# Second layer of a four-layer graph kernel: order of the value products, home of the low half of h, place of the turn

**Profiler page.** One profiled execution on the slowest core, in us unless ns is written; L12 is line 12 of the kernel. 1 busy time (PEld: TensorE's weight loads), 2 busy tenths in 40 slices (PEclk: granted clock), 3 DMA queues, 4 the chain that ended last, 5 costly groups with the idle time before them and its releaser, 6 DMA issues.

```text
span 848.1 us, 18684 instructions
## 1 busy us (share of the span) xinstructions
PE 758.9 (89%) x6577; PEld 654.0 (77%) x6577; DVE 673.4 (79%) x1330; ACT 522.9 (62%) x806; POOL 592.9 (70%) x464
## 2 busy tenths in 40 slices
PE   5899999999699999999999999998877888878997
PEld 5888888888577777777777777776766777767997
DVE  4777767677888888888988888887788888888994
ACT  3644555444577767677676777676566666555562
POOL 2523232232599899988889998998488888779873
PEclk9999999999999999999999999999999999897999
DMA  6441000000000000000000000000000000001233
GB/s 213 150 142 31 0 0 0 0 0 0 2 2 0 0 0 0 1 0 0 0 0 0 0 0 0 0 0 0 1 1 0 0 0 0 0 1 50 100 124 124
DMA packets 20913, 19.95 MB, mean 24 GB/s; under 512 B 1696, under 2 KB 20768, under 8 KB 20896
## 3 DMA queue, kind: packets, MB, share of 16 engines
q1 hardware_dynamic: 20896, 19.73, 7.1%
HBM read 11.34 MB, written 8.39 MB: 23 GB/s over the span
## 4 chain that ended last, share of the span: by engine, by line
POOL 33%; issue 31%; DVE 17%; PE 12%; ACT 5%; POOLq 1%; DMA 0%; DVEq 0%; SPq 0%; ACTq 0%
POOL pr L1037 7%; PE ps L244 6%; POOL pr L1044 5%; POOL rstd L990 5%; POOL xs L1000 4%; POOL xs L1068 3%; DVE wstage L660 3%; DVE st L544 3%; DVE mx L665 3%; PE ps L511 3%; DVE sums L670 2%; POOL p L1072 2%; POOL e L1076 2%; ACT h_t L813 2%; ACT pr L860 2%
## 5 line engine op out<-in xcount | busy, mean ns | idle before, releaser
L1037 POOL TENSOR_TENSOR pr<-wstage,mx 128x1024 f32<-128x1024 f32 x64 | 121.5, 1898 | 28.5 <-DVE mx L665 28.5
L1044 POOL TENSOR_TENSOR pr<-pr,rinv 128x1024 f32<-128x1024 f32 x64 | 120.7, 1897 | 14.2 <-DVE rinv L675 14.2
L807 ACT ACTIVATE xn<-xs,nmr,rstd 128x256 f32 (+1 forms) x192 | 99.6, 592 | 23.3 <-POOL nmr L992 23.3
L660 DVE TENSOR_TENSOR wstage<-ps,maskb 128x1024 f32<-128x1024 f32 x64 | 78.0, 1219 | 35.4 <-PE ps L353 35.0
L855 ACT ACTIVATE pr_t<-ps 128x512 f32<-128x512 f32 x128 | 72.6, 592 | 45.5 <-PE ps L366 45.5
L860 ACT ACTIVATE pr<-pr 128x1024 f32<-128x1024 f32 x64 | 67.9, 1061 | 41.7 <-POOL pr L1037 41.6
L670 DVE TENSOR_REDUCE sums<-pr 128x8 f32<-128x1024 f32 x64 | 78.0, 1219 | 19.0 <-ACT pr L860 19.0
L544 DVE BATCH_NORM_STATS2 st<-xs 128x6 f32 (+1 forms) x256 | 89.3, 411 | 4.3 <-DMA xs<-in_x_dram 4.3
L366 PE MATMUL ps<-ident,pr 128*128 128x128 f32 x512 | 78.9, 288 | 8.1 <-POOL pr L1044 6.8
L665 DVE TENSOR_REDUCE mx<-wstage 128x8 f32<-128x1024 f32 x64 | 78.1, 1220 | 2.2
L1021 POOL TENSOR_TENSOR rnrm<-nrm,expo 128x4 f32<-128x4 f32 x16 | 31.6, 1973 | 65.2 <-DVE nrm L625 65.2
(11 more groups left out here) (162 smaller groups left out, 2190.1 us busy)
## 6 DMA issues: line engine op xcount, KB each, us to landing
xs<-in_x_dram SPq DMA_DIRECT2D x16, 512.0 KB, 3.5
out_dram<-xs SPq DMA_DIRECT2D x15, 512.0 KB, 2.9
out_dram<-xs SPq DMA_DIRECT2D x2, 256.0 KB, 2.2
wq<-in_L_gnn_Wq_dram SPq DMA_DIRECT2D x1, 256.0 KB, 3.7
wk<-in_L_gnn_Wk_dram SPq DMA_DIRECT2D x1, 256.0 KB, 3.8
wv<-in_L_gnn_Wv_dram SPq DMA_DIRECT2D x1, 256.0 KB, 4.0
w_o<-in_L_gnn_Wo_dram SPq DMA_DIRECT2D x1, 256.0 KB, 5.2
wstage<-in_L_gnn_Wq_dram SPq DMA_DIRECT2D x1, 256.0 KB, 5.4
```

What stands on the lines that cost most here:

```text
L660: dve.tensor_tensor(sc[:, b2], ps[:, 0:R, b2 * C * N:(b2 + 1) * C * N].rearrange("p r (f n) -> p r f n", f=C), maskb[:].unsqueeze(1).unsqu ...
L807: i = act.activation(xn[:, b, :], xg(g, b, 1), ACT.Identity, bias=nmr[:, 0, b:b + 1], scale=rstd[:, 0, b:b + 1])
L1037: pool.tensor_tensor(pr[:, half, b2].rearrange("p r f n -> p (r f) n"), sc[:, b2].rearrange("p r f n -> p (r f) n"), bcol(mx[:, b2, :], N) ...
L1044: pool.tensor_tensor(t, t, bcol(rinv[:, b2, :], N), ALU.mult).then_inc(S("prob_ready"), 1)
```

**Old kernel.**

| what | value |
|---|---|
| median of 3 runs | 854.42 us (851.6 to 857.23) |
| span of the profiled execution | 848.1 us |
| PE busy, 300 to 400 us | 95.16 us of 100 |
| DVE busy, 300 to 400 us | 84.39 us of 100 |
| ACT busy, 300 to 400 us | 71.36 us of 100 |
| POOL busy, 300 to 400 us | 90.22 us of 100 |
| granted TensorE clock, 300 to 400 us | 1.00 of full speed |

**Task.**

```python
h = jnp.maximum(_layernorm(x, axis=-1), 0.0)
x = x + _L0_gnn_ref(h, adj, L0_gnn_Wq, L0_gnn_Wk, L0_gnn_Wv)
h = jnp.maximum(_layernorm(x, axis=-1), 0.0)
x = x + _L1_gnn_ref(h, adj, L1_gnn_Wq, L1_gnn_bq, L1_gnn_Wk, L1_gnn_bk, ...)
...
def _L1_gnn_ref(x, adj, Wq, bq, Wk, bk, Wv, bv, Wo, bo):   # x: 64 graphs x 128 nodes x 256
    H, HD = 8, 32
    q = (x @ Wq + bq).reshape(b, n, H, HD)                  # k and v likewise
    scores = jnp.einsum('bqhd,bkhd->bhqk', q, k) / jnp.sqrt(jnp.float32(HD))
    scores = scores + (1.0 - adj)[None, None, :, :] * -1000000000.0
    attn = jax.nn.softmax(scores, axis=-1)
    out = jnp.einsum('bhqk,bkhd->bqhd', attn, v).reshape(b, n, d)
    return out @ Wo + bo
```

**Patch.** Four things change, all in the second layer (a name of a line in the third follows one helper):

- The turn of the next group's `xn` goes to PSUM banks 2 and 3 and comes after the masking of the second half; before, it went to banks 0 and 1 after the masking of the first half. ScalarE rounds it from PSUM straight into `h_hi`; `h_t` is no longer written in this layer.
- `h_lo` is made by VectorE from PSUM and `h_hi`, no more by GpSimd from `h_t` and `h_hi`.
- The projections of queries take all products with `h_hi` first, and wait for `h_lo` only then.
- `pr_t` has four buffers in place of two; the transposes of a half come first, and its value products follow in one run. Two transposes stand ahead of the next scores, and the projections of the attention output are placed between the transposes.

```diff
--- before.py
+++ after.py
@@ -121,7 +121,7 @@
         pr = sb("pr", [P, 2, PB, R, C, N])
         sums = sb("sums", [P, PB, R * C])
         rinv = sb("rinv", [P, PB, R * C])
-        pr_t = sb("pr_t", [P, 2, R, N])
+        pr_t = sb("pr_t", [P, PB * C, R, N])
         o_hi = sb("o_hi", [P, C, PB * N], F32R)
         o_lo = sb("o_lo", [P, C, PB * N], F32R)
 
@@ -328,14 +328,19 @@
                 l0(g, False)
 
 
-            def project_qk(bank, w_hi, w_lo, name):
+            def project_qk(bank, w_hi, w_lo, name, lo=None):
 
                 for f in range(C):
-                    cols = slice(f * P, (f + 1) * P)
-                    for i, (w, h) in enumerate(((w_hi, h_hi), (w_lo, h_hi), (w_hi, h_lo))):
+                    for i, w in enumerate((w_hi, w_lo)):
                         for c in range(C):
-                            m = pe.matmul(ps[:, bank + f, :], w[:, c, cols], h[:, c, :], start=(i == 0 and c == 0),
-                                          stop=(i == 2 and c == C - 1), skip_group_check=True)
+                            pe.matmul(ps[:, bank + f, :], w[:, c, f * P:(f + 1) * P], h_hi[:, c, :],
+                                      start=(i == 0 and c == 0), stop=False, skip_group_check=True)
+                if lo is not None:
+                    pe.wait_ge(lo_ready, lo)
+                for f in range(C):
+                    for c in range(C):
+                        m = pe.matmul(ps[:, bank + f, :], w_hi[:, c, f * P:(f + 1) * P], h_lo[:, c, :], start=False,
+                                      stop=(c == C - 1), skip_group_check=True)
                     m.then_inc(S(name), 1)
 
             def scores(g, half):
@@ -354,42 +359,29 @@
                                           buf_b[hd, f, nodes(PB * half + b2)], start=True, stop=True)
                 m.then_inc(S("s_done"), 1)
 
-            def attend(half, p, project):
-
-
-                def turn_p(j):
+            def turn_p(half, p, j):
+
+                b2, f = divmod(j, C)
+                pe.wait_ge(S("prob_ready"), 2 * p + b2 + 1)
+                if j >= 2:
+                    pe.wait_ge(S("pt_ready"), 4 * p + j - 1)
+                for r in range(R):
+                    m = pe.transpose(ps[:, 4 + f, nodes(r)], pr[:, half, b2, r, f, :], ident[:])
+                m.then_inc(S("pt_done"), 1)
+
+            def apply_p(half, p):
+
+                pe.wait_ge(S("pt_ready"), 4 * p + 4)
+                if not (isinstance(p, int) and p == 0):
+                    pe.wait_ge(S("o_lo_ready"), p)
+                for j in range(PB * C):
                     b2, f = divmod(j, C)
-                    pe.wait_ge(S("prob_ready"), 2 * p + b2 + 1)
-                    if j >= 2:
-                        pe.wait_ge(S("pt_ready"), 4 * p + j - 1)
-                    for r in range(R):
-                        m = pe.transpose(ps[:, 4 + f, nodes(r)], pr[:, half, b2, r, f, :], ident[:])
-                    m.then_inc(S("pt_done"), 1)
-
-                def apply_p(j):
-                    b2, f = divmod(j, C)
-                    pe.wait_ge(S("pt_ready"), 4 * p + j + 1)
-                    if j == 0 and not (isinstance(p, int) and p == 0):
-                        pe.wait_ge(S("o_lo_ready"), p)
                     o = f * PB * N + b2 * N
                     for r in range(R):
                         v_cols = slice(f * P + r * HD, f * P + (r + 1) * HD)
                         m = pe.matmul(ps[r * HD:(r + 1) * HD, 6, o:o + N], vals[:, 0, 2 * half + b2, v_cols],
-                                      pr_t[:, j % 2, r, :], start=True, stop=True)
-                    return m
-
-                turn_p(0)
-                turn_p(1)
-                if project:
-                    project_o(p - 1, 0)
-                apply_p(0)
-                turn_p(2)
-                apply_p(1)
-                turn_p(3)
-                if project:
-                    project_o(p - 1, 1)
-                apply_p(2)
-                apply_p(3).then_inc(S("pv_done"), 1)
+                                      pr_t[:, j, r, :], start=True, stop=True)
+                m.then_inc(S("pv_done"), 1)
 
             def project_o(p, b2):
 
@@ -410,24 +402,35 @@
                 if not first:
                     pe.wait_ge(S("masked"), 4 * g)
                 pe.wait_ge(hi_ready, g + G + 1)
-                pe.wait_ge(lo_ready, g + G + 1)
-                project_qk(0, q1_hi, q1_lo, "q_done")
+                project_qk(0, q1_hi, q1_lo, "q_done", g + G + 1)
                 if first:
                     pe.wait_ge(S("fin0"), G)
                 project_qk(2, k1_hi, k1_lo, "k_done")
+                if not first:
+                    turn_p(1, 2 * g - 1, 0)
+                    turn_p(1, 2 * g - 1, 1)
                 scores(g, 0)
                 if not first:
-                    attend(1, 2 * g - 1, True)
-                if first:
-                    v1()
+                    project_o(2 * g - 2, 0)
+                    turn_p(1, 2 * g - 1, 2)
+                    turn_p(1, 2 * g - 1, 3)
+                    project_o(2 * g - 2, 1)
+                    apply_p(1, 2 * g - 1)
+                v1()
                 pe.wait_ge(S("masked"), 4 * g + 2)
-                turn(g + G + 1, 0)
-                if not first:
-                    v1()
-                pe.wait_ge(ht_ready, g + G + 2)
                 scores(g, 1)
+                if not first:
+                    project_o(2 * g - 1, 0)
                 pe.wait_ge(S("v1_ready"), g + 1)
-                attend(0, 2 * g, not first)
+                turn_p(0, 2 * g, 0)
+                turn_p(0, 2 * g, 1)
+                if not first:
+                    project_o(2 * g - 1, 1)
+                turn_p(0, 2 * g, 2)
+                turn_p(0, 2 * g, 3)
+                pe.wait_ge(S("masked"), 4 * g + 4)
+                turn(g + G + 1, 2)
+                apply_p(0, 2 * g)
 
             pe.wait_ge(su_lo, 1)
             l1(0, True)
@@ -487,7 +490,13 @@
             pe.wait_ge(hi_ready, 2 * G + 1)
             pe.wait_ge(lo_ready, 2 * G + 1)
             project2(0, True, True)
-            attend(1, NP - 1, True)
+            turn_p(1, NP - 1, 0)
+            turn_p(1, NP - 1, 1)
+            project_o(NP - 2, 0)
+            turn_p(1, NP - 1, 2)
+            turn_p(1, NP - 1, 3)
+            project_o(NP - 2, 1)
+            apply_p(1, NP - 1)
             sum_rows(0, True)
             for b2 in range(PB):
                 project_o(NP - 1, b2)
@@ -685,6 +694,11 @@
                 dve.tensor_tensor(xg(g, PB * half, PB), ps[:, 7, :], xg(g, PB * half, PB), ALU.add)\
                    .then_inc(S("fin1"), 1)
 
+            def lo_turned(n, bank):
+                dve.wait_ge(hi_ready, n + 1)
+                dve.scalar_tensor_tensor(flat(h_lo[:]), flat(ps[:, bank:bank + 2, :]), 0.0, f32(flat(h_hi[:])), ALU.max,
+                                         ALU.subtract).then_inc(lo_ready, 1)
+
             def l1(g, first, stats_args):
                 mask_max(g, 0)
                 if not first:
@@ -697,6 +711,7 @@
                 mask_max(g, 1)
                 if not first:
                     add1(g - 1, 1, 2 * g - 1)
+                lo_turned(g + G + 1, 2)
                 sum_probs(2 * g + 1, 1, 0)
                 o_lo_part(2 * g)
                 sum_probs(2 * g + 1, 1, 1)
@@ -724,9 +739,7 @@
                 dve.wait_ge(S("e_ready"), g + 1)
                 dve.scalar_tensor_tensor(e2[:], e2[:], ALPHA, e2[:], ALU.mult, ALU.max).then_inc(S("lr_ready"), 1)
                 if not last:
-                    dve.wait_ge(hi_ready, g + 2 * G + 2)
-                    dve.scalar_tensor_tensor(flat(h_lo[:]), flat(ps[:, 5:7, :]), 0.0, f32(flat(h_hi[:])), ALU.max,
-                                             ALU.subtract).then_inc(lo_ready, 1)
+                    lo_turned(g + 2 * G + 1, 5)
                 dve.wait_ge(S("masked2"), g + 1)
                 dve.tensor_reduce(mx2[:], e2[:], AX_X, ALU.max).then_inc(S("max2_ready"), 1)
                 stats(g + 2 * G + 3, *stats_args)
@@ -812,9 +825,9 @@
                 act.wait_ge(turned, n + 1)
                 act.activation(h_t[:], ps[:, bank:bank + 2, :], ACT.Relu).then_inc(ht_ready, 1)
 
-            def hi_part(n):
-                act.wait_ge(ht_ready, n + 1)
-                act.activation(h_hi[:], h_t[:], ACT.Copy).then_inc(hi_ready, 1)
+            def hi_turned(n, bank):
+                act.wait_ge(turned, n + 1)
+                act.activation(h_hi[:], ps[:, bank:bank + 2, :], ACT.Relu).then_inc(hi_ready, 1)
 
             normalise(0, 0)
             h_part(0, 5)
@@ -852,7 +865,7 @@
 
             def take_turned(p, j):
                 act.wait_ge(S("pt_done"), 4 * p + j + 1)
-                act.activation(flat(pr_t[:, j % 2]), ps[:, 4 + j % C, :], ACT.Copy).then_inc(S("pt_ready"), 1)
+                act.activation(flat(pr_t[:, j]), ps[:, 4 + j % C, :], ACT.Copy).then_inc(S("pt_ready"), 1)
 
             def exponent(p, half, b2):
```

(36 more changed lines are left out.)

**After the run.** Slower: a run takes 5.3% more time than it did.

| | before | after |
|---|---|---|
| median, us | 855.73 (851.6 to 857.23, 4 runs) | 897.57 (897.38 to 904.79, 4 runs) |
| ratio | 1 | 1.053, 95% interval 1.0479 to 1.058 |
| span of the profiled execution, us | 848.1 | 895.7 |
| granted TensorE clock, 260 to 580 us | 1.00 | 0.95 |
| a group of the second layer, us | 23.3 | 25.2 to 25.5 in four quick ones, 26.7 to 26.9 in eleven long ones |

The change made the kernel 5% slower, and all of it lies in the second layer: VectorE's first masking of the first group begins at 215.66 us before and 216.05 after, that of the last group at 565.60 and 612.68. Those are 46.7 us of the 47.6 by which the spans differ. (The medians differ by 41.8 us, since the profiled execution of before was one of its quick ones.)

What follows compares the result with a forecast made beforehand. A loop between VectorE and TensorE was taken to set the group's period, 8.2 us over TensorE plus 15.1 us on VectorE. Turn, rounding and hand-overs add 2.2 us a group, 16 times, 35 us: 889 us, range 873 to 901.

Steps and rivals of the forecast that it cites:

- taking the subtraction off GpSimd: Second layer, GpSimd: removing its 2.38 us a group lies outside the VectorE-TensorE loop; opposite case, GpSimd the true limit, 816 us.
- VectorE's subtraction would cost nothing: Second layer, VectorE: the new subtraction, about 1.25 us by estimate, falls into VectorE's 2.34 us gap.
- the 2.34 us that VectorE idles ahead of the next masking: VectorE's gap until projections and scores end at 425.78, forecast to take in its new subtraction of about 1.25 us.
- the run of value products would be off the loop: Second layer, TensorE: the longer run of value products saves some gaps of 0.2 us, off the loop.
- eight transposes ahead of the scores would mostly fill a wait: Second layer, TensorE: eight transposes placed ahead of the scores mostly fill a wait; no separate size given.
- The sum for the loop: Between last masking and projections: turn and rounding, about 1.0 + 1.1 us, and 0.1 to 0.3 us hand-overs; 2.2 us a group.
- 2.2 us a group, 16 times: 35 us: Second layer: the loop's added 2.2 us in each of 16 groups makes the kernel 35 us slower.

**Why the prediction was right in direction and short in size.**

The forecast was 889 us, 35 us over before; measured were 897.6 us, 41.8 over. The main cause of the measured outcome is the new place of the turn. A loop between VectorE and TensorE sets a group's length: TensorE's next projections and scores need the PSUM banks that VectorE's last masking of a group frees, and VectorE's next masking needs these scores. Behind that last masking, turn and rounding now stand in the loop. The projections start 2.33 us after it and not 0.25. With the low half on VectorE and the products in one run, but the turn early (and the first transposes of probabilities behind the scores), the kernel took 859.2 us, 23.76 us a group against 23.3 before. With the turn late and the products and transposes in the order of before, it took 890.9 us, 25.46 us a group at full clock. As changed, the kernel took 897.6 us, and 884.0 with added work that kept the clock up.

- That taking the subtraction off GpSimd, 2.38 us a group, would bring nothing held. GpSimd's two large passes only wait longer (92.8 us in all between 300 and 640 us, 24.5 before), and with the subtraction back on GpSimd, the turn early and the first transposes behind the scores the kernel took 854.0 us, the time before.
- That VectorE's subtraction would cost nothing held for the changed kernel: it takes 1.224 us, and the trace shows no wait of the projections for `h_lo`. It did not come out of the 2.34 us that VectorE idles ahead of the next masking, as was forecast: that idle time is still 2.29 us, and the subtraction lies in time that the late turn added to the loop. That it costs nothing holds only there. With the turn put back and nothing else, TensorE waited 2.10 us for `h_lo` and the kernel took 907.9 us.
- That the run of value products would be off the loop held: with turn, low half and first transposes as before it left the time at 854.0 us against 854.2.
- That eight transposes ahead of the scores would mostly fill a wait held in the changed kernel (projections to masking 8.05 us against 7.91). With turn and low half as before they waited for GpSimd's scaling and cost 0.93 us a group (867.0 us).
- The sum for the loop, 2.2 us a group for turn, rounding and hand-overs, held at full clock: with 16 added transposes, fourteen groups took 356.2 us (241.66 to 597.86) against 326.2 before (239.42 to 565.60), 2.14 us a group.
- The step that was mis-sized is the last one, "2.2 us a group, 16 times: 35 us". It took every TensorE term at full clock. The changed kernel's fourteen groups took 371.4 us (241.31 to 612.68), 3.23 us a group over before. The 1.09 us that were left out are the granted clock: it stood at 0.95 over the layer, and fell behind the 2.59 us of idle time ahead of the turn, to 0.54 in a stretch that was read. Turn, value products and first projections then ran slowly, on the loop. Filling that idle time with work of no use took the kernel from 897.6 to 884.0 us, 13.5 us.

The idle time itself could have been read beforehand: TensorE's order after the change leaves it nothing to do from the last transposes of probabilities to the last masking. The Trainium skill, "TensorE: Matmul & The Clock Gate", section "Loop structure matters more than you think", warns that a long wait between matmuls, there for DMA, sends TensorE back to its slow clock; the trace agrees in the stretch that was read, 1.00 ahead of the wait for VectorE and 0.54 behind it, while two groups with the same wait kept 1.00. What decides which groups drop is open: with the products ahead of the turn, groups with 0.77 and 1.11 us of idle time ran at 0.73 and at 1.00. Left open too is what the late turn would cost with the low half on GpSimd; that was not tried.

**What to carry to other kernels.**

When an operation is moved behind a wait, its duration counts only if that wait closes the loop that sets the period; here it did, and 2.1 us of short work came back in every group, while 2.38 us taken off a nearly full engine brought nothing. Ask also what the engine will do while it waits in the new order: TensorE's granted clock fell behind the new idle time in most groups, and the next, now critical, work ran at a lower speed. And parts of a change that were fitted to each other cannot be judged by undoing one: look in the trace whether another wait has taken its place before reading the time.

**What the runs showed of the hardware that was not expected.**

- Of thirteen groups with 2.59 us of idle time ahead of the turn, eleven were long, with turn, value products or projections slowed (granted clock 0.54 where it was read), and two were quick at 1.00. The other two of the fifteen groups, the first with 1.72 us and the last with 2.47, were quick too. With 1.91 us of transposes in that time all groups were quick, at 1.00 over 260 to 580 us.
- A VectorE subtraction with both inputs in SBUF and a GpSimd pass over SBUF ran nearly one after the other: with GpSimd first, VectorE's took 2.54 us in place of 1.22; with VectorE first by 0.16 us, GpSimd's took 2.81 in place of 1.90. With one input in PSUM, VectorE's took 1.23 us beside the same GpSimd pass, which kept its 1.90. The Trainium skill, "SBUF — State Buffer", section "SBUF: two separate sides", states this: a VectorE instruction with two SBUF inputs and a GpSimd instruction that reads SBUF share ports that whoever starts first holds to its end. The traces agree: run strictly one after the other, the two slowed durations would be, as an estimate from these numbers, 2.69 us (1.90 + 1.22 - 0.43, the difference of the two starts) and 2.96 (1.22 + 1.90 - 0.16), and both came out 0.15 us shorter.
